# Last stage of a four-layer kernel: router, picks, weights and weighings in other slots, weights' product behind the down product

### Which function is being tuned?

```python
# attention over the batch axis, x is [1024 positions, 4, 128]
q = x @ q_weight                                  # 16 heads x 8
w = softmax(-(|q_t|^2 + |q_s|^2 - 2 q_t.q_s) / sqrt(8), axis=s)
y = (w-weighted sum of values) @ out_w.T + out_b
x = layernorm(x + y)
# 16 experts (width 64), the two best of each token, and a shared expert
r = sigmoid(x @ gate_w + gate_b)
values, indices = top_k(r, 2)
values = values / sum(values)
h = silu(x @ wg[e]) * (x @ wu[e])
x = layernorm(x + x + shared(x) + sum_k values[k] * (h @ wd[e])[indices[k]])
```

### What was edited?

In the last stage's slot functions, on every engine: the turn of chunk u-1 and its router products come one slot sooner (slots 2 and 3), the two picks both in slot 4, the weights in slot 5; shares stay in slot 5 behind the weights, and the two weighings come in slots 6 and 7, behind `shared`, where both stood between `shared` of slot 5 and `gated` of slot 6. The next chunk arrives in slot 3 behind `shared` and the logits instead of in slot 4 ahead of `gated`. The product M (`share`) comes behind the down product in each slot. The sigmoid's exponential comes ahead of the attention's. GpSimd gathers chunk 1 behind the first norm's step. No instruction is added or removed.

```diff
--- before.py
+++ after.py
@@ -1667,26 +1667,23 @@
                     k = NJ1 * (u - 2) + j
                     if live(u - 2):
                         gate_up(u - 2, j)
-                    if j == 0:
-                        if live(u - 1):
-                            form(u - 1)
-                        if live(u - 2):
-                            combine(u - 2)
-                    elif live(u - 2):
-                        share(u - 2, j)
+                    if j == 0 and live(u - 1):
+                        form(u - 1)
+                    if j == 0 and live(u - 2):
+                        combine(u - 2)
                     if 0 <= k - LAG < KS:
                         down(k - LAG)
                     if j == 0 and live(u):
                         rows_turned(u)
-                    if j == 0 and live(u - 2):
-                        share(u - 2, 0)
+                    if live(u - 2):
+                        share(u - 2, j)
                     if j == 1 and live(u):
                         project(u)
                     if j == 2 and live(u - 3):
                         last_turned(u - 3)
+                    if j == 2 and live(u - 1):
+                        normed_turned(u - 1)
                     if j == 3 and live(u - 1):
-                        normed_turned(u - 1)
-                    if j == 4 and live(u - 1):
                         route(u - 1)
                     if j == 8 and live(u):
                         sums_turned(u)
@@ -1796,12 +1793,12 @@
                         rows_home(u)
                     if j == 1 and live(u - 1):
                         norm2.scalar_apply(act, y2, X[:, u - 1], u - 1)
-                    if j == 3 and live(u - 1):
+                    if j == 2 and live(u - 1):
                         normed_home(u - 1)
+                    if j == 4 and live(u - 1):
+                        sigmoids(u - 1)
                     if j == 4 and live(u):
                         exponentials(u)
-                    if j == 4 and live(u - 1):
-                        sigmoids(u - 1)
                     if j == 8 and live(u):
                         sums_home(u)
 
@@ -1960,12 +1957,6 @@
                         differences(u)
                     if j == 3 and live(u):
                         distances(u)
-                    if j == 4 and live(u + 1):
-                        arrive(u + 1)
-                    if j == 6 and live(u):
-                        weigh(u, 1)
-                    if j == 8 and live(u - 1):
-                        weights(u - 1)
                     if live(u - 2):
                         gated(u - 2, j)
                     if j == 0 and live(u - 1):
@@ -1974,15 +1965,19 @@
                         shared(u - 2, j)
                     if j == 2 and live(u - 3):
                         ended(u - 3)
+                    if j == 3 and live(u - 1):
+                        logits(u - 1)
+                    if j == 3 and live(u + 1):
+                        arrive(u + 1)
                     if j == 4 and live(u - 1):
-                        logits(u - 1)
+                        pick_one(u - 1)
+                        pick_other(u - 1)
+                    if j == 5 and live(u - 1):
+                        weights(u - 1)
                     if j == 5 and live(u):
                         shares(u)
-                        weigh(u, 0)
-                    if j == 6 and live(u - 1):
-                        pick_one(u - 1)
-                    if j == 7 and live(u - 1):
-                        pick_other(u - 1)
+                    if j in (6, 7) and live(u):
+                        weigh(u, j - 6)
 
                 nc.vector.memset(wt[:], 0.0).then_inc(init, 1)
                 dve.wait_ge(init, 1)
@@ -2006,15 +2001,16 @@
                         norm2.pool_shift(pool, u - 1)
                     if j == 2 and live(u - 3):
                         norm1.pool_shift(pool, n4(u - 3))
-                    if j == 4 and live(u + 1):
+                    if j == 3 and live(u + 1):
                         norm.pool_shift(pool, n2(u + 1))
+                        if u < 0:
+                            get_chunk(1)
                         if live(u + 3):
                             get_chunk(u + 3)
 
                 for k in range(4):
                     pool.wait_ge(st_y[k], 16 * NBLK // 4)
                 get_chunk(0)
-                get_chunk(1)
                 periods(slot)
```

### Where does the old version spend its time?

The page is one execution under the profiler, slowest core; times in us unless marked ns, Lnnn a source line. Parts: engine busy times, 40 slices in busy tenths (PEclk is TensorE's granted clock), DMA queues, the critical chain, the costliest instruction groups (busy, mean ns, idle before and its releaser), DMA issues. The chain is left out here.

```text
span 1777.2 us, 28181 instructions
## 1 busy us (share of the span) xinstructions
PE 1577.1 (89%) x8941; PEld 750.0 (42%) x8941; DVE 1037.9 (58%) x2399; ACT 775.1 (44%) x1364; POOL 592.5 (33%) x597
## 2 busy tenths in 40 slices
PE   5799999999999999999999999995479549888898
PEld 2344444444444434444444444433457434333332
DVE  4455656656566555655566646666623267777775
ACT  3345444445444544545445454442034234444432
POOL 4253451533515335254253451511700231110000
PEclk8799999999999999999999999997589759999999
DMA  3512020220211202102022020002211100000000
GB/s 104 169 34 69 1 69 4 78 69 1 69 28 42 81 1 69 52 18 69 1 69 69 1 69 1 4 1 97 91 47 55 42 15 6 13 12 7 12 6 13
DMA packets 106717, 73.77 MB, mean 42 GB/s; under 512 B 5249, under 2 KB 100761, under 8 KB 106318
## 3 DMA queue, kind: packets, MB, share of 16 engines
q1 hardware_dynamic: 104526, 67.76, 12.6%
q0 software_dynamic: 2048, 4.20, 0.8%
HBM read 24.23 MB, written 47.71 MB: 40 GB/s over the span
## 5 line engine op out<-in xcount | busy, mean ns | idle before, releaser
L741 ACT ACTIVATE P<-S,keyb 128x386 f32<-128x386 f32 (+7 forms) x512 | 296.5, 630 | 375.1 <-PE S L536 375.0
L532 PE MATMUL S<-QT,KT 64*128 64x512 f32 (+5 forms) x1792 | 381.5, 481 | 9.5 <-DVE KT L879 7.3
L1059 POOL TENSOR_TENSOR rn<-nm,half 128x12 f32<-128x12 f32 x128 | 302.0, 2364 | 88.8 <-DVE nm L816 85.4
L1082 POOL TENSOR_SCALAR_AFFINE_SELECT P<-P 128x256 f32<-128x256 f32 (+1 forms) x256 | 155.8, 609 | 527.2 <-ACT P L741 527.1
L914 DVE TENSOR_TENSOR Psum<-Psum,P 128x1796 f32<-128x1796 f32 (+7 forms) x256 | 281.8, 1101 | 38.0 <-PE O L557 18.3
L557 PE MATMUL O<-P,V 128*64 128x512 f32 (+5 forms) x1536 | 255.4, 436 | 3.4 <-POOL P L1082 3.4
L532 PEld LDWEIGHTS S<-QT,KT 64*128 64x128 f32 (+1 forms) x1792 | 159.1, 180 | 199.8 <-issue 190.8
L430 PE MATMUL W<-xT,wts 128*128 128x512 f32 x256 | 144.8, 662 | 9.7 <-DVE QT L875 7.2
L536 PE MATMUL S<-GQ,GK 64*128 64x512 bf16 (+5 forms) x896 | 151.4, 305 | 0.0
L936 DVE TENSOR_TENSOR part<-W,rden 128x512 f32<-128x512 f32 x128 | 82.4, 686 | 92.6 <-PE W L605 92.6
L557 PEld LDWEIGHTS O<-P,V 128*64 128x64 f32 (+1 forms) x1536 | 79.8, 135 | 110.5 <-issue 96.1
(11 more groups left out here) (218 smaller groups left out, 2159.5 us busy)
## 6 DMA issues: line engine op xcount, KB each, us to landing
xg<-zero SPq DMA_DIRECT2D x16, 1216.0 KB, 6.9
yg<-zero SPq DMA_DIRECT2D x16, 1216.0 KB, 10.5
wts<-in_w_qkv SPq DMA_DIRECT2D x16, 384.0 KB, 3.7
gu<-in_gu SPq DMA_DIRECT2D x1, 2816.0 KB, 9.3
xb<-xg SPq DMA_DIRECT2D x40, 64.0 KB, 1.8
yg<-yb SPq DMA_DIRECT2D x40, 64.0 KB, 1.6
X<-in_x SPq DMA_DIRECT2D x4, 512.0 KB, 4.5
wo<-in_w_out SPq DMA_DIRECT2D x16, 128.0 KB, 2.3
```

The source lines that it names most:

```text
L532: nc.tensor.matmul(S[hh][0:m, at + c:at + c + w], KT[d, r, p, jt * P:jt * P + m], QT[d, r, p, Q0[jt] + c:Q0[jt] + c + w], start=True, stop ...
L741: nc.scalar.activation(probs(p, jt)[0:m, hh, 0:n], S[hh][0:m, at:at + n], ACT.Exp, bias=keyb[0:m, r, (2 * p + hh) * NKT + jt:(2 * p + hh) ...
L1059: nc.gpsimd.tensor_tensor(rn[:, c, u], nm[:, c, u], powers, ALU.pow).then_inc(rn_ok, 1)
L1082: nc.gpsimd.affine_select(own, own, [[0, 2], [1, w]], ALU.is_ge, 0.0, base=NNULL if jt == 0 else 0, channel_multiplier=-1).then_inc(cut, 1)
```

### How long did it take before?

| what | value |
|---|---|
| median of 3 runs | 1779.0 us (1776.77 to 1779.16) |
| profiled execution | 1778.88 us, span 1777.2 us |
| TensorE busy | 1577.1 us (89%) |
| VectorE busy | 1037.9 us (58%) |
| ScalarE busy | 775.1 us (44%) |
| GpSimd busy | 592.5 us (33%) |
| last stage | from about 1404 us to the end of the span |

### Faster or slower?

The kernel needs nearly the same time, 0.38% less.

| | before | after |
|---|---|---|
| median | 1779.07 us (6 runs, 1776.77 to 1779.71) | 1771.86 us (6 runs, 1770.61 to 1775.13) |
| ratio to before | | 0.9962, 95% interval 0.9951 to 0.9973 |
| profiled execution, its span | 1778.88 us, 1777.2 us | 1775.13 us, 1773.3 us |
| TensorE busy, VectorE busy | 1577.1, 1037.9 us | 1571.6, 1037.8 us |
| mean granted TensorE clock | 0.932 | 0.934 |

The change gains 7.2 us, 0.4%. The profiled execution of after is the slowest of its six, 3.3 us above the median, so its trace shows 3.9 us of the gain (1777.2 - 1773.3).

What follows compares the result with a forecast made beforehand. It took VectorE's unbroken work from slot 4 to the second weighing to bound each last-stage period. Six periods gaining 6 us against a start loss of 5.5 us made about no change: 1778 us, range 1768 to 1785.

Steps and rivals of the forecast that it cites:

- the 6.8 us of wait and low clock: Each period before: TensorE's 4.5 us wait ahead of M plus an estimated 2.3 us of slow products; only partly recovered.
- VectorE's unbroken work up to the second weighing: From slot 4 to the second weighing VectorE never pauses, about 17.7 us; the turn of o1 now waits for it.
- The period of 39.8 to 40.3 us: Forecast length of each of six last-stage periods, from 41.0 us: about 1 us less each, 6 us in all.
- The VectorE-bound stretch: Slot 4 to the second weighing, where VectorE was forecast to work without a pause for about 17.7 us.
- The router products moved ahead of it: Route ahead of slot 4's gate products: about 1.4 us of TensorE work moves ahead of the VectorE-bound stretch.
- The stalls "presumably at full clock": TensorE's single stall in a period becomes three shorter ones, presumably with its products at full clock.
- The slower side that the forecast allowed for: Second weighing's wait reaches 3 us a period and takes the full clock: period 41 us, 1785 us; chance of slower 0.25.
- The low clock of the kernel before, estimated at 2.3 us a period: Slow Y and G products behind TensorE's 4.5 us wait before M, estimated to cost 2.3 us a period.
- The loss at the start, 5.5 us: Chunk 0's picks and weights ahead of chunk 1's weighings delay chunk 1's o1; net loss about 5.5 us.
- the side that had 0.33: Whole kernel faster by over 0.2%, given a chance of 0.33.
- the case that came, a period of 39 us and 1772 us: Faster alternative for the last stage's periods: 39 us each, kernel at 1772 us; chance of over 0.2% faster 0.33.

### Why the prediction missed the gain, though its range held it

**What made the time.** In this stage TensorE makes, in each of nine slots, the gate and up products G and U, the spread weights M and the down product Y; VectorE answers with hid, the hidden rows that Y reads. A period runs from one turn of o1 to the next, the turn being TensorE's transposes of the attention's weighed values in slot 8. In each of six periods VectorE had held hid back behind its shares and both weighings, TensorE had waited about 4.5 us for it, and its next products had run at the low clock: 5.9 us at a mean granted clock of 0.52. All of that stood on the way to the turn of o1, while o1 itself had long been ready (8.6 us in the period shown). The change spreads this VectorE work over slots 4 to 7. From VectorE's product silu times U of slot 4 to the turn of o1 it took 20.3 us before (1562.15 to 1582.41) and takes 17.2 us after (1565.36 to 1582.55); the stretch from the turn to slot 4 went from 20.8 to 21.05 us at full clock, and to 22.8 us in periods that begin with slow products. The six periods together went from 245.6 to 235.8 us in the traces. A later start of chunk 1's o1 took 6.8 us of it back, of which 0.7 us came in again ahead of it. Measured: 1779.1 to 1771.9 us.

**That no instruction goes and the 6.8 us of wait and low clock do not all come back: right.** TensorE still waits 2.6 to 4.4 us a period, in the shown one 4.2 us in four pieces (0.23, 1.71, 0.34 and 1.93 us).

**That VectorE's unbroken work up to the second weighing bounds the period: right, and shown.** Moving the 2.1 us of the weights behind the second weighing, with VectorE's busy time unchanged, brought periods that begin with slow products from 39.9 us down to 37.7 to 37.9 us, the others from 38.2 to 36.3 us, the mean period from 39.3 to 37.2 us, and the kernel from 1771.9 to 1762.6 us.

**The period of 39.8 to 40.3 us: the term that was mis-sized.** It measured 38.2 to 39.9 us, 39.3 on average, so six periods gave 9.8 us instead of the forecast 6. Two parts of the count were too long. The VectorE-bound stretch was put at 17.7 us with the turn behind it, and measured 17.2 us up to the turn. The router products moved ahead of it were charged with 1.4 us; at full clock the stretch ahead of slot 4 grew by 0.3 us. VectorE works without a pause from its product of slot 2 to that of slot 4 both before (1554.14 to 1562.15) and after (1557.21 to 1565.36), so the order on TensorE does not set that stretch; 0.22 us of what joined it is the router's logits. At full clock the period came to 38.2 us, and a second miss, the clock, hid part of this one.

**The stalls "presumably at full clock": wrong.** The clock fell once around each of the six turns of chunks 2 to 7 in the trace after, too. It came alternately ahead of the turn of o1, where TensorE waits for VectorE anyway and it costs nothing, and behind it, where TensorE's products hold VectorE up and it costs about 1.6 us. A period that begins so takes 39.9 us, one that does not 38.2 to 38.5 us. Three of the six begin so, and the first, behind the long wait at the start, takes 39.4 us. With M put back ahead of the down product, and nothing else undone, slow products began only the first period, all six took 38.1 to 38.7 us, 5.7 us less in all, and the kernel took 1770.1 us. The slower side that the forecast allowed for, a wait for the second weighing that takes the full clock with it, came half: the wait was 1.9 us and not 3, the clock fell, and the period still shrank.

**The low clock of the kernel before, estimated at 2.3 us a period: about right.** Filling the 4.5 us wait of the kernel before with idle products, which leaves every other instruction in its order, shortened the way from M to the turn of o1 from 7.21 to 4.57 us in four of six periods, the mean period from 40.9 to 39.1 us, and the kernel from 1778.6 to 1767.9 us. So a gain larger than the whole change's lay in the clock alone.

**The loss at the start, 5.5 us: about right.** Counted from the stage's first VectorE instruction, the turn of chunk 1 came 6.1 us later. With the old order in period 1 alone the trace ended 6.1 us sooner at equal periods; the medians, 1768.9 beside 1771.9 us, show half of that.

**What M behind the down product does.** The forecast gave it no term. Done alone in the kernel before it gave 1771.1 us and a mean period of 39.8 us, as it takes one slow down product (2.08 us a pair) from between the wait and the turn of o1. Beside the new order on VectorE it gives nothing: from M of slot 7 to the turn it is 5.96 us with slow products and without, since VectorE sets that time now. So the place of M alone and the rest of the change alone (1770.1 us) are each worth about the whole, and they don't add. Within the rest, the new places of the arrival, of the router products and of the exponentials were not put back one by one, so their shares stay open.

**The sum.** Forecast -6 + 5.5, "about no change", with a chance of 0.42 for a time within 0.2%; the measured gain of 0.4% fell to the side that had 0.33. The forecast had named the case that came, a period of 39 us and 1772 us. That both numbers came so close is in part luck, since the traced execution, with 39.3 us a period, took 1775.1 us. Measured in the trace: -9.8 for the periods and about +6 for the start. The runs beside the profiled one were 2.5 to 4.5 us faster than it, and their mean granted clock was higher: 0.934 in the profiled one, 0.937 in the three of 1771.8 to 1772.6 us, 0.939 in the two of 1770.6 and 1770.7 us. This fits fewer slow products behind the turn of o1; only the profiled execution has a trace, so where they were missing stays open.

### What carries over to other kernels?

When two engines hand a period over to each other, write down the one event that starts the next period and count only what stands ahead of it on each engine: 2.1 us of VectorE's work moved from ahead of that event to behind it gave 9 us over the kernel with nothing removed. Before a block of work is spread over slots, look at the first period as well, where no other work hides it. A wait of TensorE can cost itself and the slow products behind it, so ask whether these products stand on the path or fill a wait; here they cost about 1.6 us a period in the first case and nothing in the second.

### What did the runs show of the hardware?

After a wait of 4.0 to 4.7 us TensorE's products ran at 1.2 GHz in every period before (a pair of Y at 2.08 us beside 1.12). With no wait above 1.94 us ahead of them they still did so around each of the six later turns of o1 in the kernel after, ahead of the turn and behind it by turns, with the same instructions each time. With fourteen idle products in two of these waits, TensorE was busy in 1.90 of the 2.33 us ahead of the turn; the clock then fell ahead of none of the six turns, but still behind three. With eighteen idle products in the 4.5 us wait of the kernel before it stayed full in four of six periods.

The Trainium skill, "TensorE: Matmul & The Clock Gate", in "What's actually happening" of Part 1, says that the activity is watched in a free-running window and that the same kernel therefore shows a different number of slow products from run to run. The runs agree in so far as the mean granted clock of the changed kernel was 0.934 to 0.939 over six runs, and as two stretches with equal waits, 1580.00 to 1582.33 us and 1618.20 to 1620.56 us of the changed kernel with its waits filled by idle products, were followed by a granted clock of 1.00 and of 0.62. What decided between them no run here shows.
